# A rotary attention stage with its scores in one-pass float32r, the operands split in two and restacked through DRAM

## What was changed

Queries and keys, after the rotary turn, are copied by ScalarE to float32r (the high part), and GpSimd subtracts that from the float32 value (the rest). Both parts of all four tensors go to DRAM (two transfers of 512 KB per batch), and six transfers of 256 KB with a row stride of 4 bring them back, stacked: within a strip of 32 rows, a head has its 8 dimensions in three slots, so that high x high, high x rest and rest x high are summed in one matmul; the fourth slot stays zero. A step of two heads per strip is 8 matmuls of 256 columns, a step of four heads (second half of the keys) 16 of 128 columns. Masking of the queries goes away. A batch is scored two turns after its projection instead of one, and the value projection gets a place of its own in PSUM. The rows of the projection weights are reordered on the host.

```diff
+SLOT_PARTS = ((0, 0), (0, 1), (1, 0))
+SLOTS = len(SLOT_PARTS)
+ROOM_FOR = STRIP // DK
...
+        spilled = nc.dram_tensor("split_parts", (2, 2, 2, P, 2, T), FP32, kind="Internal").ap()
         xT = sb("xT", [P, 2, T])
-        parts = sb("rot_parts", [P, 2, 2, T])
-        rot = sb("rot", [P, 2, T])
-        queries = [sb(f"queries{i}", [P, 2, HS, T]) for i in range(2)]
-        keys = [sb(f"keys{i}", [P, 2, T]) for i in range(2)]
+        parts = sb("rot_parts", [P, 2, 2, 2, T])
+        rot = sb("rot", [P, 2, 2, T])
+        split = sb("split", [P, 2, 2, 2, T], FP32R)
+        stacked = [[sb(f"{name}{i}", [P, HS, 2, T], FP32R) for i in range(2)] for name in ("queries", "keys")]
+        queries, keys = stacked
...
-        yT_ps = ps("yT_ps", [P, T])
-        vpad_zero = sem("c_vpad_zero")
+        yT_ps = ps("yT_ps", [P, 2, T])
...
+        SCORE, LAST = 2, 3
+        SKEW = LAST
...
+            sp.wait_ge(cleared, 3)
+            def turn(t, par, lo, hi):
+                q = (par + 1) % 2
+                if lo <= 1 <= hi:
+                    b = t - 1
+                    wait(sp, s1_done, (b - 1) * STEPS)
+                    for qk in range(2):
+                        sp.wait_ge(spill_out[qk], b * 16 + 16)
+                        for k in range(SLOTS):
+                            sp.dma_start(stacked[qk][q][k:P:ROOM_FOR, :, :, :].bitcast(FP32),
+                                         spilled[q, qk, SLOT_PARTS[k][qk]].rearrange("(g r) kind t -> r g kind t", g=HS)).then_inc(stacked_in[q], 16)
                 if lo == 0:
                     wait(sp, v_done, t - 1)
                     sp.dma_start(xT[:, par, :], n_sb[:, bass.ds(t * T, T)]).then_inc(xT_in[par], 16)
+                    if at(t - 1):
+                        sp.wait_ge(stacked_in[par], (t - par) * (SLOTS * 16))
+                    for qk in range(2):
+                        sp.wait_ge(rest_done, 2 * t + qk + 1)
+                        sp.dma_start(spilled[par, qk].rearrange("part p kind t -> p part (kind t)"),
+                                     split[:, qk, :, :, :].rearrange("p part kind t -> p part (kind t)").bitcast(FP32)).then_inc(spill_out[qk], 16)
             turns(sp, turn, B, SKEW)
...
+            def value_rows(b, par):
+                pe.wait_ge(xT_in[par], (b - par) * 8 + 16)
+                wait(pe, yT_out, b)
                 for j in range(J):
-                    last = pe.matmul(job_ps[:, 0, j * D:(j + 1) * D], lhsT=xT[:, q, j * P:(j + 1) * P], rhs=wv[:, :], start=True, stop=True)
+                    last = pe.matmul(yT_ps[:, 1, j * D:(j + 1) * D], lhsT=xT[:, par, j * P:(j + 1) * P], rhs=wv[:, :], start=True, stop=True)
                 last.then_inc(v_done, 1)
-            def scores(b, q, k):
+            def scores(b, par, k):
                 n = b * STEPS + k
                 pair, piece = divmod(k, PIECES)
                 if k == 0:
-                    pe.wait_ge(rot_done, (b + 1) * JOBS)
-                    pe.wait_ge(first_masked, b + 1)
-                    pe.wait_ge(second_masked, b + 1)
+                    pe.wait_ge(stacked_in[par], (b - par) * (SLOTS * 16) + 2 * SLOTS * 16)
                 wait(pe, second_out, n)
                 wait(pe, prod_done, n - 1)
-                for kind, dst, done in ((1, s2_ps, s2_done), (0, s1_ps[k % 2], s1_done)):
-                    for i in range(2):
-                        strip = strip_rows(kind, 2 * pair + i)
-                        if piece < 2:
-                            last = pe.matmul(dst[:, i, :], lhsT=keys[q][strip, kind, 0:P],
-                                             rhs=queries[q][strip, kind, 2 * piece:2 * piece + 2, :].rearrange("p s t -> p (s t)"),
-                                             start=True, stop=True)
-                        else:
-                            last = pe.matmul(dst[:, i, :].rearrange("p (s t) -> p s t", s=HS), lhsT=keys[q][strip, kind, P:T],
-                                             rhs=queries[q][strip, kind, :, P:T], start=True, stop=True)
-                    last.then_inc(done, 1)
-            def values(b, q, pair):
+                groups = range(2 * piece, 2 * piece + 2) if piece < 2 else range(HS)
+                first, width = (0, T) if piece < 2 else (P, P)
+                for c, g in enumerate(groups):
+                    for kind, dst, done in ((1, s2_ps, s2_done), (0, s1_ps[k % 2], s1_done)):
+                        for i in range(2):
+                            strip = strip_rows(kind, 2 * pair + i)
+                            last = pe.matmul(dst[:, i, c * width:(c + 1) * width], lhsT=keys[par][strip, g, kind, first:first + P],
+                                             rhs=queries[par][strip, g, kind, first:T], start=True, stop=True)
+                        if c == len(groups) - 1:
+                            last.then_inc(done, 1)
+            def values(b, par, pair):
                 if pair == 0:
                     pe.wait_ge(v_out, b + 1)
-                    wait(pe, yT_out, b)
                 pe.wait_ge(masked, b * STEPS + (pair + 1) * PIECES)
                 for i in range(2):
                     m = 2 * pair + i
@@ -647,46 +669,41 @@
                                 weighted = prod[:, pair, s // 2, i, (s % 2) * T:(s % 2 + 1) * T]
                             else:
                                 weighted = prod[:, pair, 2, i, s * P:(s + 1) * P]
-                            last = pe.matmul(yT_ps[s * STRIP:(s + 1) * STRIP, j * P:T], lhsT=vpad[q][:, head:head + STRIP],
+                            last = pe.matmul(yT_ps[s * STRIP:(s + 1) * STRIP, 0, j * P:T], lhsT=vpad[par][:, head:head + STRIP],
                                              rhs=weighted, start=(m == 0 and j == 0),
                                              stop=(m == HM - 1 and j == J - 1), skip_group_check=True)
                 last.then_inc(pv_done, 1)
             def turn(t, par, lo, hi):
-                q = (par + 1) % 2
-                scoring = lo <= 1 <= hi
+                scoring = lo <= SCORE <= hi
                 for k in range(STEPS):
                     if scoring:
-                        scores(t - 1, q, k)
+                        scores(t - SCORE, par, k)
                     if lo == 0 and k in JOB_AT:
-                        if k == 3 and scoring:
-                            pe.wait_ge(v_out, t)
                         job(t, JOB_AT[k])
-                    if k == 2:
-                        if lo <= 2 <= hi:
-                            values(t - 2, par, 1)
-                        if scoring:
-                            pe.wait_ge(xT_in[q], (t - 1 - q) * 8 + 16)
-                            pe.wait_ge(job_out, t * JOBS + 2 if lo == 0 else B * JOBS)
-                            value_rows(t - 1, q)
+                    if k == 2 and lo <= LAST <= hi:
+                        values(t - LAST, (par + 1) % 2, 1)
+                    if k == 3 and scoring:
+                        value_rows(t - SCORE, par)
                     if k == 5 and scoring:
-                        values(t - 1, q, 0)
+                        values(t - SCORE, par, 0)
             turns(pe, turn, B, SKEW)
...
+                        qk, kind = divmod(j, 2)
+                        if kind == 0:
+                            wait(dve, rot_done, 2 * (t - 1) + qk + 1)
+                        dve.wait_ge(jobs_done, t * JOBS + j + 1)
+                        dve.tensor_tensor(parts[:, qk, kind, :, :], job_ps[:, :, :], table[:, :, :], ALU.mult).then_inc(job_out, 1)
+                    if lo <= SCORE <= hi:
+                        b = t - SCORE
...
+            for qk in range(2):
+                for i in range(2):
+                    last = pool.memset(stacked[qk][i][:, :, :, :].bitcast(FP32), 0.0)
+                last.then_inc(cleared, 1)
+            pool.wait_ge(consts_in, 48)
+            def turned(t, qk):
+                wait(pool, high_done, 2 * (t - 1) + qk + 1)
+                pool.wait_ge(job_out, t * JOBS + 2 * qk + 2)
+                pool.tensor_tensor(rot[:, qk, :, :], parts[:, qk, :, 0, :], parts[:, qk, :, 1, :], ALU.add).then_inc(rot_done, 1)
+            def rest(t, qk):
+                pool.wait_ge(high_done, 2 * t + qk + 1)
+                pool.tensor_tensor(split[:, qk, 1, :, :], rot[:, qk, :, :], split[:, qk, 0, :, :].bitcast(FP32), ALU.subtract).then_inc(rest_done, 1)
             def turn(t, par, lo, hi):
                 for k in range(STEPS):
-                    if lo == 0 and k in JOB_AT:
-                        j = JOB_AT[k]
-                        n = t * JOBS + j
-                        if j == 0:
-                            wait(pool, first_masked, t)
-                            target = rot[:, 0, :]
-                        elif j == 1:
-                            wait(pool, second_masked, t)
-                            target = rot[:, 1, :]
-                        else:
```

(167 more changed lines are left out.)

## The computation

```python
def _L1_attn_ref(x, Wq1, Wk1, Wq2, Wk2, Wv, Wout):   # B, T, C = 32, 256, 128; H, D = 16, 8
    q1, k1, q2, k2, v = (proj(W) for W in (Wq1, Wk1, Wq2, Wk2, Wv))   # (x @ W.T).reshape(B, T, H, D)
    q1, k1, q2, k2 = (_apply_rotary(u, cos, sin) for u in (q1, k1, q2, k2))
    s1 = jnp.einsum('bqhd,bkhd->bhqk', q1, k1)
    s2 = jnp.einsum('bqhd,bkhd->bhqk', q2, k2)
    causal = jnp.tril(jnp.ones((T, T), dtype=bool))
    pattern = jnp.where(causal, s1 / D * (s2 / D), 0.0)
    return jnp.einsum('bhqk,bkhd->bqhd', pattern, v).reshape(B, T, C) @ Wout.T
```

## The kernel as it stood

| | |
|---|---|
| median of 3 runs | 1212.32 us (1212.21 to 1212.58) |
| the profiled execution | 1212.21 us, span 1210.2 us |
| attention from 300 to 500 us of the span, busy: TensorE | 197.86 us of 200 |
| the same, VectorE / ScalarE / GpSimd | 133.75 / 114.06 / 151.33 us |
| granted TensorE clock there, DMA share | 1.00, 0.03 |
| whole span: TensorE / VectorE / ScalarE / GpSimd busy | 79% / 61% / 46% / 58% |

### One profiled run, no edit

How to read it: one execution, slowest core, us unless ns; L and a number is a source line. 1 busy time by engine, 2 the same in 40 slices (tenths; PEclk the granted TensorE clock), 3 DMA queues, 4 the chain that set the end, 5 groups by cost and what they waited for, 6 DMA issues and landing times. The chain is left out here.

```text
span 1210.2 us, 23974 instructions
## 1 busy us (share of the span) xinstructions
PE 954.2 (79%) x6328; PEld 540.4 (45%) x6329; DVE 733.4 (61%) x2256; ACT 555.2 (46%) x1177; POOL 702.1 (58%) x893
## 2 busy tenths in 40 slices
PE   5576775499999999999999964565319999989885
PEld 1254554244444444444444434554305555555443
DVE  5247888356666666666666644777724444436776
ACT  6434554245555555555555533665504444431110
POOL 6267777567777777777777733777710000007885
PEclk8668876589999999999999985566559999999998
DMA  5000000000000000000000017553232222212222
GB/s 147 29 1 1 0 0 1 9 10 10 10 9 9 9 9 9 9 9 9 9 9 13 4 48 238 183 182 124 75 111 67 70 69 70 70 52 62 77 69 70
DMA packets 82486, 59.26 MB, mean 49 GB/s; under 512 B 8977, under 2 KB 75922, under 8 KB 82450
## 3 DMA queue, kind: packets, MB, share of 16 engines
q1 hardware_dynamic: 59202, 38.29, 10.5%
q10 hardware_dynamic: 19152, 12.17, 3.3%
q0 software_dynamic: 4096, 8.40, 2.4%
HBM read 29.46 MB, written 16.78 MB: 38 GB/s over the span
## 5 line engine op out<-in xcount | busy, mean ns | idle before, releaser
L749 ACT COPY second_sb<-s_ps 128x1024 f32<-128x1024 f32 x192 | 194.5, 1013 | 176.8 <-PE s_ps L627 121.7
L695 DVE TENSOR_TENSOR prod<-s_ps,second_sb 128x1024 f32<-128x1024 f32 x192 | 233.8, 1217 | 32.5 <-ACT second_sb L749 32.5
L1394 POOL DMA_INDIRECT f_routed<-expert_results,f_place_at x64 | 69.6, 1087 | 226.1 <-DVE f_place_at L1350 208.7
L726 POOL TENSOR_SCALAR_AFFINE_SELECT prod<-prod 128x512 f32<-128x512 f32 (+1 forms) x192 | 151.1, 787 | 81.0 <-DVE prod L695 80.8
L687 DVE TENSOR_TENSOR rot_parts<-job_ps,rot_table 128x512 f32<-128x512 f32 x128 | 88.5, 691 | 142.7 <-PE job_ps L604 142.7
L604 PE MATMUL job_ps<-n_sb,wproj 128*128 (+1 forms) x512 | 149.4, 415 | 5.4 <-POOL vpad L701 2.9
L627 PE MATMUL s_ps<-queries,keys 32*128 32x512 f32 x1024 | 147.2, 645 | 7.0 <-ACT second_sb L749 2.8
L604 PEld LDWEIGHTS job_ps<-n_sb,wproj 128*128 128x128 f32 x512 | 89.2, 194 | 110.1 <-DVE rot_parts L687 51.8
L732 POOL TENSOR_SCALAR queries<-rot,head_mask 128x256 f32<-128x256 f32 x128 | 115.8, 922 | 0.2 <-POOL rot L720 0.2
L1235 DVE TENSOR_TENSOR hid<-gu_ps,silu 128x256 f32<-128x256 f32 x95 | 40.3, 424 | 102.7 <-ACT silu L1259 102.7
L1217 PE MATMUL gu_ps<-w,xsT 128*128 x190 | 99.9, 608 | 0.0
(11 more groups left out here) (180 smaller groups left out, 1673.2 us busy)
## 6 DMA issues: line engine op xcount, KB each, us to landing
xs<-expert_rows SPq DMA_DIRECT2D x95, 64.0 KB, 1.8
expert_results<-res ACTq DMA_DIRECT2D x95, 64.0 KB, 1.6
x_sb<-in_L_attn_x SPq DMA_DIRECT2D x16, 256.0 KB, 2.8
xT<-n_sb SPq DMA_DIRECT2D x32, 128.0 KB, 2.0
yT<-n_sb SPq DMA_DIRECT2D x16, 256.0 KB, 2.4
w<-in_routed_gate SPq DMA_DIRECT2D x16, 256.0 KB
w<-in_routed_up SPq DMA_DIRECT2D x16, 256.0 KB
w<-in_routed_down SPq DMA_DIRECT2D x32, 128.0 KB
```

Source lines behind the costliest of these rows:

```text
L695: dve.tensor_tensor(prod[:, pair, piece, :, :], s1_ps[k % 2][:, :, :], second[:, k % 2, :, :], ALU.mult).then_inc(prod_done, 1)
L726: pool.affine_select(tile, tile, pattern=[[0, 2 * PIECE // width], [1, P]], compare_op=ALU.is_ge, fill=0.0, base=0, channel_multiplier=-1) ...
L749: act.copy(second[:, k % 2, :, :], s2_ps[:, :, :]).then_inc(second_out, 1)
L1394: pool.indirect_dma_start(out=routed[:, par, k * D:(k + 1) * D], out_offset=None, in_=results[:, :], in_offset=bass.IndirectOffsetOnAxis(a ...
```

## Forecast, written ahead of the run

TensorE was taken to bound the kernel at 14.62 us per batch. 32 batches saving 2.3 us each give 74 us, less about 20 us of fill: net 54 us, predicted 1158 us, range 1115 to 1215.

## Timing with the edit

The kernel now needs 1.6% more time.

The changed kernel takes 1231.91 us (median of 4 runs, 1231.27 to 1233.5) beside 1212.26 us for the kernel before: a ratio of 1.0165, 95% interval 1.0148 to 1.0183. It is slower by about 20 us, where 54 us less were forecast.

What follows compares the result with a forecast made beforehand.

Steps and rivals of the forecast that it cites:

- 2.3 us less: Attention loop: each of 32 batches was to save 2.3 us, 74 us in all.
- the fill: Start of the attention stage: one more turn of skew, clearing four large tiles and first trip through memory, about 20 us.
- TensorE bounded the loop: Attention loop before the change: TensorE sets the pace, 14.62 us per batch with almost no TensorE time free.
- the scores get cheaper: TensorE's score steps: 0.45 us for 8 matmuls, 0.8 us for 16; 3.4 us per batch instead of 6.4.
- GpSimd was not in front: GpSimd per batch: loses masking and four additions, gains four operations of about 1.4 us, to 10.3 us, close behind.
- the pace of a batch: Attention loop: TensorE's chain leaves 11.6 us; with steps held by the eviction, a batch was put at 12.3 us.
- The 1.7 us from step to step: Score steps: ScalarE's 1.01 us eviction plus about 0.7 us of matmul and signalling sets the pace beside a lone projection.
- one clause on a clock that might fall: TensorE in the loop: a clock that falls because the engine waits more would eat the gain; no size given.
- The transfers: Trip through memory: 2.5 MB per batch needs about 11 us; last spill 3.5 us and loads about 5 us fit their turn.
- The strongest rival: Transfers in the loop overlap badly: five of 3.5 us make 17.5 us per batch, about 1320 us; slower overall 0.17.

## Review

### Why the prediction was wrong

**Main cause.** The change made TensorE's score steps cheaper, as meant, and gave all of it back in the loop: a batch costs 14.53 us against 14.54, where 2.3 us less were forecast. In ScalarE's queue a cast of the rotated keys stood ahead of the eviction that TensorE's next score step needs, and this cast waits for GpSimd. TensorE stood still for 1.85 us in every batch, and afterwards its granted clock was at 1.2 instead of 2.4 GHz for 3.4 us, in 7 batches of 24 for 6.8 us. With this cast put behind the eviction, and nothing else changed, the kernel took 1173.9 us instead of 1231.9. With the cast left in place and TensorE kept busy in the gap by matmuls that nobody uses, it took 1176.6 us. The second takes back the clock alone (a batch of 12.80 us); the first takes away the stand-still too, but TensorE then waited for the keys, so a batch was still 12.92 us. The 20 us by which the kernel is slower than before are nearly all the fill: the first output of the stage comes 18.0 us later. The other 2 us lie behind the stage, and their cause is open.

**Right: TensorE bounded the loop, and the scores get cheaper.** I estimated 0.45 us for a step of 8 matmuls and 0.8 for one of 16; the trace has 0.44 and 0.59 (452.85 to 453.44). Six steps cost 2.9 us instead of 6.4; TensorE's own work at full clock falls from 14.6 to 11.1 us per batch. I took the number of matmuls to be the limit; it is not the only one, as a matmul of 128 columns takes 0.037 us and one of 256 takes 0.055. GpSimd was not in front, as forecast: its new operations took 1.28 us each instead of 1.4.

**Wrong: the pace of a batch, "I put the batch at 12.3 us"; it was 14.53.** This is the step that failed. It summed ScalarE's 1.01 us eviction with 0.7 us of matmul and signalling around it and took the eviction to start when the scores are there. The two new casts on ScalarE had no term; ScalarE is busy only 106 us of 200, so by load they are nearly free. What counts is the place in the queue: the cast of the keys sits between two evictions, and what it waits for comes from TensorE through VectorE and GpSimd. TensorE's own 11.1 us, the stand-still of 1.85 and 1.7 for the clock make 14.6, close to the 14.53 measured. The 1.7 us from step to step were not the mistake: where nothing stood ahead of the eviction it took 1.6 us (456.65 to 458.26, with the cast moved). From the end of the second key projection (452.78) over its product (453.51), one subtraction and one mask of other data, to the end of the addition at 456.67 there are 3.9 us. The diff has all of that: the order of calls on each engine.

**Named but not priced: the clock.** The forecast had one clause on a clock that might fall and gave it no term. The kernel before ran its loop at 1.00, and from 300 to 500 us its TensorE has no wait in the list. The run with TensorE kept busy in the gap puts the clock at 1.7 us per batch, 55 us in all. The two lengths of the slow stretch agree with that: 3.4 us more at the lower level made a batch 1.4 us longer. The Trainium skill, page "TensorE: Matmul & The Clock Gate", section "HAM oscillation — how this bites in real kernels", describes a loop whose every pass waits and then starts again at half clock. This trace agrees that it happens once per batch, with a difference: TensorE resumed at full clock and fell to 0.50 only at 459.7 us, 1.4 us later. With the cast moved, waits of up to 1.54 us passed at a clock of 1.00, and those of 1.62 us and more were each followed by a fall.

**The transfers, partly right.** I said that 2.5 MB fit inside a batch and that the last spill and its loads fit into their turn. At 14.5 us per batch that held: leaving out a third of the loads changed 1231.9 to 1230.6 us, within the spread of the runs. The strongest rival, 17.5 us per batch by transfers that do not overlap (1320 us), did not happen. But for the 12.3 us that I forecast it was wrong. From the end of a turn to the last landing of the keys pass about 12 us: the subtraction ends 4.1 us after the turn does, the spill takes 3 us, and the loads follow it. I had counted 8.5 us (3.5 for the spill and 5 for the loads), without the first part. With the cast moved, TensorE waited for the keys 18.0 us in 250, and a batch was 12.92 us; with the cast moved and a third of the loads left out, and with them one term of the scores, it was 11.54 us and the kernel took 1134.5 us.

**Right in size: the fill, "about 20 us".** The first output is 18.0 us later. The first projection starts 6.8 us later (239.1 against 232.3), as GpSimd clears four tiles of 128x2048 in 7.1 us, and projections without scores last 24.3 us (239.1 to 263.4) instead of 12.4, with 2.0 us of waiting for the first trip through memory among them. Clearing on VectorE, with TensorE not waiting for it, made the kernel 2.8 us faster: the four tiles took 8.2 us there, and VectorE's first product had to wait for them.

**What stays open.** That a stand-still and not light work lowers the clock rests on two runs: full clock from 500 to 600 us with one-pass scores and the cast moved, and full clock with the gap filled. The length of a wait was varied by no run; that all falls in the loops came after waits of 1.6 us and more is what the traces happened to hold. Nor did any run put GpSimd's addition of the keys ahead of the subtraction and the mask of other data, behind which it came 1.9 us later. Full accuracy with the loads shortened in another way, which would keep the 11.5 us, was not tried.

### What to carry to other kernels

When an engine gets a new operation, look at what stands behind it in its queue and not only at its load: a 0.62 us cast that waits for another engine held back the eviction that TensorE needed and cost 58 us in the whole kernel. When a change takes work off the engine that sets the pace, put a term for its clock into the sum, since a wait that appears can cost more than its own length: here 1.85 us of standing still brought 1.7 us of slow clock with it. And follow a new trip through memory from the last operation that feeds it to the landing, and compare it with the batch you hope for, not with the one you have.

### What the runs showed of the hardware that was not expected

- A wait of 1.85 us per batch was enough: TensorE's granted clock was at 0.50 for 3.4 us, in 7 batches of 24 for 6.8 us (the mean of the loop is 0.85), although it was busy all the time after the wait. Adding 128 useless matmuls made the kernel 55 us faster.
- The clock fell at no fixed distance from the wait: TensorE resumed at 442.62, 458.29 and 604.70 us, and the clock fell at 442.7, 459.7 and 606.5 us.
- Score matmuls of 32 rows in one-pass float32r take 0.055 us each at 256 columns (8 in 0.44 us) and 0.037 us at 128 (16 in 0.59 us), in steps spread over the four strips of 32 rows.
- A clearing of 128x2048 float32 takes 1.76 us on VectorE and 1.78 us on GpSimd (two in 3.55 us). On VectorE one started only every 2.1 us (230.06, 232.20, 234.34, 236.49), so four took 8.2 us there and 7.1 on GpSimd.
